# First batch's rotary work on VectorE, two ring fills on ScalarE, an earlier stack read, and later int8 weight transfers

**Trace summary.** The page is one execution under the profiler, slowest core; times in us unless marked ns, Lnnn a source line. Parts: engine busy times, 40 slices in busy tenths (PEclk is TensorE's granted clock), DMA queues, the critical chain, the costliest instruction groups (busy, mean ns, idle before and its releaser), DMA issues.

```text
span 839.4 us, 13815 instructions
## 1 busy us (share of the span) xinstructions
PE 693.8 (83%) x4513; PEld 518.7 (62%) x4513; DVE 515.2 (61%) x1202; ACT 445.2 (53%) x928; POOL 495.4 (59%) x732
## 2 busy tenths in 40 slices
PE   6289888798888998687999989979858667999967
PEld 4266556565467877575656656645536546789946
DVE  2665676476375444376666754784626573799925
ACT  3355755655664563526678557545543512577514
POOL 5948888866767777835547457475572540255520
PEclk9599999898999998899999989997968678799989
DMA  5794574561270001353647536684546110245453
GB/s 164 216 267 111 130 180 119 142 133 41 77 126 1 1 15 48 120 83 113 178 95 177 154 69 163 181 200 128 155 147 164 52 57 19 90 140 158 147 217 121
DMA packets 55885, 102.82 MB, mean 122 GB/s; under 512 B 9796, under 2 KB 23880, under 8 KB 54696
## 3 DMA queue, kind: packets, MB, share of 16 engines
q1 hardware_dynamic: 42928, 73.09, 34.2%
q0 software_dynamic: 8416, 23.30, 9.5%
q10 hardware_dynamic: 4472, 5.54, 2.0%
HBM read 49.60 MB, written 45.01 MB: 113 GB/s over the span
## 4 chain that ended last, share of the span: by engine, by line
PE 45%; POOL 21%; DVE 13%; issue 9%; ACT 7%; DMA 2%; ACTq 1%; SPq 0%; POOLq 0%; DVEq 0%
PE ps L2079 5%; PE ps L2036 5%; PE ps L2475 5%; PE ps L2062 4%; PE ps L1920 4%; POOL prob L861 3%; POOL fT L911 3%; PE ps L2492 3%; DVE negmax L1516 3%; PE ps L2203 3%; PE ps L1941 3%; POOL rstd L845 2%; DVE den L1524 2%; PE ps L2058 2%; POOL swap_sb L815 2%
## 5 line engine op out<-in xcount | busy, mean ns | idle before, releaser
L1516 DVE TENSOR_REDUCE negmax<-ps 128x2 fp32r<-128x512 f32 (+4 forms) x304 | 186.5, 625 | 119.2 <-PE ps L2036 116.1
L2036 PE MATMUL ps<-kT,qT 127*128 127x192 f32 (+5 forms) x512 | 161.7, 386 | 0.0
L1176 ACT ACTIVATE prob<-ps 128x512 f32<-128x512 f32 (+1 forms) x192 | 94.7, 524 | 69.5 <-PE ps L2062 68.2
L861 POOL TENSOR_SCALAR_AFFINE_SELECT prob<-prob 128x512 f32<-128x512 f32 (+1 forms) x192 | 113.1, 618 | 0.0
L2036 PEld LDWEIGHTS ps<-kT,qT 127*128 127x128 f32 (+1 forms) x512 | 100.2, 210 | 2.9
L2079 PE MATMUL ps<-prob,v_aug 128*32 128x256 f32 (+4 forms) x1024 | 81.8, 429 | 10.4 <-POOL prob L861 8.8
L1172 ACT ACTIVATE prob<-ps 128x384 f32<-128x384 f32 (+1 forms) x128 | 65.3, 546 | 42.0 <-PE ps L2058 41.1
L1029 POOL DMA_INDIRECT token_y<-ys_sb,y_row x47 | 45.2, 961 | 71.6 <-DVE ys_sb L1875 71.0
L2062 PE MATMUL ps<-qT,kT 128*128 128x512 f32 (+3 forms) x256 | 76.1, 354 | 5.8 <-ACT prob L1176 5.7
L1189 ACT ACTIVATE x_all<-x_all,shift,rstd 128x256 f32<-128x256 f32 x48 | 28.8, 600 | 87.1 <-POOL shift L848 87.1
L2029 PE MATMUL ps<-band,ident_b 128*128 128x384 bf16 (+1 forms) x128 | 49.6, 388 | 24.9 <-DMA kT<-stack_k 18.1
(11 more groups left out here) (238 smaller groups left out, 1637.6 us busy)
## 6 DMA issues: line engine op xcount, KB each, us to landing
stack_q<-hi_sb SPq DMA_DIRECT2D x16, 512.0 KB, 3.0
turned_o<-oT SPq DMA_DIRECT2D x32, 256.0 KB, 2.1
stack_k<-hi_sb SPq DMA_DIRECT2D x12, 512.0 KB, 3.6
qT<-stack_q SPq DMA_DIRECT2D x16, 384.0 KB, 4.7
qT<-stack_q SPq DMA_DIRECT2D x32, 192.0 KB, 4.6
kT<-stack_k SPq DMA_DIRECT2D x32, 192.0 KB, 5.0
xs_sb<-slot_x SPq DMA_DIRECT2D x47, 129.0 KB, 2.1
w_sb<-in_w POOLq DMA_DIRECT2D x16, 352.0 KB, 3.2
```

The source lines that it names most:

```text
L861: ins = pool.affine_select(out=sel, in_=sel, compare_op=ALU.is_ge, fill=0.0, base=base, pattern=[[0, GH], [sign, hi_q - lo_q]], channel_mu ...
L1176: act.activation(prob1[:, part % PROB_BUFS, i % GH, 0:cols], ps[:, bank, 0:cols], ACT.Exp, scale=SCALE).then_inc(exped[1].sem, 1)
L1516: dve.tensor_reduce(out=negmax[:, g % 2, t, j * m:(j + 1) * m], in_=ps[:, k % 2, 0:m * n].rearrange("p (h n) -> p h n", n=n), axis=AX.X, o ...
L2036: ins = pe.matmul(dst[:, jj, :], qT[l][r][0:RAW_ROWS[l], k if l == 0 else k % 2, t * P:(t + 1) * P], kT0[r][0:RAW_ROWS[0], k0:k0 + n] if l ...
```

**Starting point.**

| what | value |
|---|---|
| time, median of 3 runs | 836.18 us (832.57 to 836.73) |
| profiled execution | 841.2 us, span 839.4 us |
| mean granted TensorE clock | 0.906 |
| TensorE, DVE, ACT, GpSimd busy | 83%, 61%, 53%, 59% |
| first block copied out by ACT (begins) | 14.30 us |
| low half of the first q block written (issued) | 28.33 us |
| first final score (step 2) | 55.28 us |

**Computes.**

```python
def _L0_attn_ref(x, wq, wk, wv, wo, sink):            # x: (4, 512, 256)
    q = (x @ wq).reshape(B, T, 16, 16).transpose(0, 2, 1, 3)
    k = (x @ wk).reshape(B, T, 4, 16).transpose(0, 2, 1, 3)
    v = (x @ wv).reshape(B, T, 4, 16).transpose(0, 2, 1, 3)
    q, k = _apply_rope(q, cos, sin), _apply_rope(k, cos, sin)
    att = einsum(q, repeat(k, 4)) * hd ** (-0.5) + sink
    att = jax.nn.softmax(where(|i - j| <= 64, att, -inf))
    return einsum(att, repeat(v, 4)).reshape(B, T, C) @ wo
def _L0_ffn_ref(x, w_gate, w_up, w_down, s_gate, s_up, s_down):   # int8, 256 x 1024 x 256
    return (silu(x @ w_gate * s_gate) * (x @ w_up * s_up)) @ w_down * s_down
x = _layernorm(x + _L0_attn_ref(x, ...))
x = _layernorm(x + _L0_ffn_ref(x, ...))
x = _layernorm(x + _L1_attn_ref(x, ...))              # 4 x 512 tokens, causal, rotary
x = _layernorm(x + _L1_ffn_ref(x, ...))               # 16 experts, top 2, one shared
```

**Patch.** DVE does all three rotary operations and the low half for the first batch's three blocks, which GpSimd shared before. ACT, and no more GpSimd, fills rings 2 and 3, and its order around the weights' high halves is changed. The read of group 0's k stack is issued ahead of q's, and group 1's stack is read before block q1 is written. GpSimd issues the three int8 weight transfers inside the attention loop, at s = 6, 7 and 8, and not ahead of it. TensorE does 40 matmuls on an unused bank ahead of attention instead of 4.

```diff
--- before.py
+++ after.py
@@ -602,12 +602,12 @@
                 else:
                     sp.wait_ge(zeroed.sem, RING_READY[r])
                 if l == 0:
-                    written(0, N_KINDS[0] * b)
-                    written(0, N_KINDS[0] * b + 1 + gg // 2)
                     q_rows = q_dram[0][b, gg // 2].rearrange("r (e l j) t -> l (r e) (j t)", e=HD, l=2)
                     k_rows = k_dram[0][b, 0].rearrange("r (e h) t -> h (r e) t", e=HD)
+                    written(0, N_KINDS[0] * b)
+                    sp.dma_start(kT0[r][0:STACKED, :].bitcast(F32), k_rows[gg]).then_inc(stacked[r][0].sem, 16)
+                    written(0, N_KINDS[0] * b + 1 + gg // 2)
                     sp.dma_start(qT0[r][0:STACKED, :, :].bitcast(F32), q_rows[gg % 2]).then_inc(stacked[r][0].sem, 16)
-                    sp.dma_start(kT0[r][0:STACKED, :].bitcast(F32), k_rows[gg]).then_inc(stacked[r][0].sem, 16)
                     return
                 written(1, N_KINDS[1] * b + gg // 2 * 2)
                 written(1, N_KINDS[1] * b + gg // 2 * 2 + 1)
@@ -643,12 +643,13 @@
             write(0, 0)
             write(0, 1)
             read(0, 0)
+            read(0, 1)
             write(0, 2)
 
             def stream(l):
 
                 for s in range(STEPS_OF_ATTENTION):
-                    if s + 1 < ALL_G:
+                    if s + 1 < ALL_G and (l == 1 or s >= 1):
                         read(l, s + 1)
                     if s >= 4:
                         o_read_in(l, s - 4)
@@ -750,16 +751,10 @@
             then(pool.tensor_copy(ident_r[:], ident[:]))
             assert n_made[0] == MADE_EARLY
 
-            def ring_of(r):
-
-                pool.tensor_copy(kT0[r][:], k_col0[:].to_broadcast([P, T]))
-                pool.tensor_copy(qT0[r][:], q_col[:, r * GH:(r + 1) * GH].unsqueeze(2).to_broadcast([P, GH, T])).then_inc(rings_high.sem, 1)
-
-            def load_ffn_weights():
-
-                pool.dma_start(wg_sb[:], w_gate.bitcast(I8).rearrange("(k p) n -> p k n", p=P)).then_inc(w_int8.sem, 16)
-                pool.dma_start(wu_sb[:], w_up.bitcast(I8).rearrange("(k p) n -> p k n", p=P)).then_inc(w_int8.sem, 16)
-                pool.dma_start(wd_sb[:], w_down.bitcast(I8).rearrange("(k p) n -> p k n", p=P)).then_inc(w_int8.sem, 16)
+            def load_ffn_weight(i):
+
+                dst, w = ((wg_sb, w_gate), (wu_sb, w_up), (wd_sb, w_down))[i]
+                pool.dma_start(dst[:], w.bitcast(I8).rearrange("(k p) n -> p k n", p=P)).then_inc(w_int8.sem, 16)
 
             def rest_of_constants():
 
@@ -806,8 +801,6 @@
             def rotated(l, n):
 
                 pool.wait_ge(*raw_put[l].ge(n + 1))
-                if n < 2:
-                    pool.wait_ge(tables_in.sem, 16)
                 if n >= 2:
                     pool.wait_ge(*lo_put[l].ge(n - 1))
                 pool.tensor_tensor(out=rope_sb[:, n % 2, :], in0=raw_sb[:, n % 2, :], in1=rot[:, 0, :],
@@ -875,14 +868,7 @@
                     pool.wait_ge(*v_made[1].ge(TT // 2))
                 pool.dma_start(w13_sb[:, e, :, :], w13[:, e, :, :]).then_inc(w13_in.sem, 16)
 
-            for n in range(N_KINDS[0]):
-                rotated(0, n)
-                if n >= 1:
-                    block_low(0, n - 1)
-            block_low(0, 2)
-            ring_of(2)
-            ring_of(3)
-            load_ffn_weights()
+            pool.wait_ge(*lo_put[0].ge(N_KINDS[0]))
             biases()
             for s in range(STEPS_OF_ATTENTION):
                 g, c = s - 2, split_chunk(s)
@@ -904,6 +890,8 @@
                     rstd_of(0, t)
                 if s == 3:
                     rest_of_constants()
+                if 6 <= s < 9:
+                    load_ffn_weight(s - 6)
 
             def down_low(n):
                 m = n % NI
@@ -1206,21 +1194,30 @@
                 act.activation(xF[b % 2][:, 0, :, t % NT * P:(t % NT + 2) * P], ps[:, bank, :].rearrange("p (k q) -> p k q", k=KC),
                                ACT.Copy).then_inc(xf_hi.sem, 1)
 
+            def ring_of(r):
+
+                act.wait_ge(made.sem, MADE_EARLY)
+                act.activation(kT0[r][:], k_col0[:].to_broadcast([P, T]), ACT.Copy)
+                act.activation(qT0[r][:], q_col[:, r * GH:(r + 1) * GH].unsqueeze(2).to_broadcast([P, GH, T]), ACT.Copy
+                               ).then_inc(rings_high.sem, 1)
+
             head_high(0, 0, 7)
             head_high(0, 2, 6)
             raw = (wqkv0, wo0, wqkv1, wo1)
             for i in range(1, 4):
                 act.dma_start(w_raw[i][:], raw[i].rearrange("(k p) n -> p k n", p=P)).then_inc(w_in[i].sem, 16)
-            for n in range(N_KINDS[0]):
-                if n == 2:
-                    v_copy0(0, 3)
-                block_out(0, n, n)
-                if n >= 1:
-                    block_high(0, n - 1)
-            block_high(0, 2)
+            block_out(0, 0, 0)
+            block_out(0, 1, 1)
+            block_high(0, 0)
+            v_copy0(0, 3)
+            block_high(0, 1)
+            block_out(0, 2, 2)
             for i, dst in ((1, wo_s[0]), (2, wqkv_s[1]), (3, wo_s[1])):
                 act.wait_ge(w_in[i].sem, 16)
                 act.activation(dst[:, 0, :, :], w_raw[i][:], ACT.Copy).then_inc(w_hi.sem, 1)
+            ring_of(2)
+            block_high(0, 2)
+            ring_of(3)
 
             for s in range(STEPS_OF_ATTENTION):
                 g = s - 2
@@ -1603,18 +1600,42 @@
                 after(dve.tensor_reduce(out=slot_f[:], in_=hot[:], axis=AX.X, op=ALU.add))
                 dve.tensor_copy(slot[:, turn * NT:(turn + 1) * NT, :], slot_f[:]).then_inc(slotted.sem, 1)
 
+            def first_rotated(n):
+
+                dve.wait_ge(*raw_put[0].ge(n + 1))
+                if n == 0:
+                    dve.wait_ge(tables_in.sem, 16)
+                if n >= 2:
+                    dve.wait_ge(*lo_put[0].ge(n - 1))
+                dve.tensor_tensor(out=rope_sb[:, n % 2, :], in0=raw_sb[:, n % 2, :], in1=rot[:, 0, :],
+                                  op=ALU.mult).then_inc(cosd[0].sem, 1)
+                dve.tensor_tensor(out=swap_sb[:, n % 2, :], in0=swap_sb[:, n % 2, :], in1=rot[:, 1, :],
+                                  op=ALU.mult).then_inc(sined[0].sem, 1)
+                rope(0, n)
+
+            def first_low(n):
+
+                dve.wait_ge(*hi_put[0].ge(n + 1))
+                if n >= 2:
+                    dve.wait_ge(*stack_put[n % 2][0].ge(32 * (n // 2)))
+                dve.tensor_tensor(out=lo_sb[:, n % 2, :], in0=rope_sb[:, n % 2, :], in1=hi_sb[:, n % 2, :].bitcast(F32),
+                                  op=ALU.subtract).then_inc(lo_put[0].sem, 1)
+
             head_low(0, 0, 7)
             head_low(0, 2, 6)
             dve.wait_ge(made.sem, MADE_EARLY)
             ring_of(0)
-            rope(0, 0)
-            rope(0, 1)
+            first_rotated(0)
+            first_rotated(1)
+            first_low(0)
+            first_low(1)
             ring_of(1)
-            rope(0, 2)
             for i, dst in ((1, wo_s[0]), (2, wqkv_s[1]), (3, wo_s[1])):
                 dve.wait_ge(w_hi.sem, i + 1)
                 dve.tensor_tensor(out=dst[:, 1, :, :], in0=w_raw[i][:], in1=dst[:, 0, :, :].bitcast(F32),
                                   op=ALU.subtract).then_inc(w_lo.sem, 1)
+            first_rotated(2)
+            first_low(2)
 
             for s in range(STEPS_OF_ATTENTION):
                 blocks, before, b, projs, inv = blocks_of(0, s), blocks_of(0, s - 1), turned_batch(s), proj_tiles(0, s), inverted_chunk(0, s)
@@ -2117,7 +2138,7 @@
             for n in range(N_KINDS[0]):
                 block_of(0, n, n)
             v_turn0(0, 3)
-            keep_clock(4)
+            keep_clock(40)
             pe.wait_ge(made.sem, MADE_EARLY)
 
             def summed_by(l, s):
```

**After the run.** The kernel needs nearly the same time, 0.46% less.

The change makes the kernel a little faster: 832.18 us against 837.12 us (medians of 20 runs each). The ratio of the two, estimated from the single runs, is 0.9954 with a 95% interval of 0.9936 to 0.9973: 3.9 us (2.3 to 5.4 us), 0.46%. The two medians lie 4.9 us apart, within that interval. One of the changed kernel's 20 runs, of 1039.52 us, was a slow one and doesn't enter the ratio. Timed again later, the changed kernel took 830.51 us against 834.21 us, ratio 0.9952 (0.9922 to 0.9982).

The account below looks back on a forecast made before the run. The first batch's serial chain was taken to set attention's start. Gains of 6.3 and 1.5 us less 1.5 us gave 6.3 us, with less crowded transfers 7 us: 829.0 us, between 824.0 and 834.0 us; faster by over 0.5% 0.76.

Parts of the forecast that it names:

- The chain of the first batch: Ahead of attention: with rotation on DVE at 0.7 us an operation, TensorE starts 6.3 us earlier, at about 31 us.
- The forecast's account of the old chain: Before attention: ACT copies, GpSimd multiplies twice at 1.29 us, DVE adds in 1.66 us, ACT rounds, GpSimd subtracts, in series.
- The two transfer steps: Between q0's low half and TensorE's start: the write keeps its 2.2 us, the read's landing its 6.6 us.
- The clock term: Attention steps 0 and 1: 40 idle matmuls fill 18 to 28 us, and a warm TensorE gains 1.5 us.
- The price of the late weights: Inside attention: three weight issues, 2.65 us together, move to a stretch where GpSimd is busy; about 1.5 us lost.
- The forecast's way to a slower kernel: Steps 7 to 9: weights delay small transfers and masks several us a step, idle matmuls cost clock; about 838 us; slower 0.04.
- Less crowding in the opening: Opening of attention: less crowded transfers add a little, taking the gain from 6.3 to 7 us.
- The path to the end: After the opening: later steps have no clock of their own, so the earlier start reaches the kernel's end.

**Why the prediction was partly right and partly wrong.**

**The main cause.** The change gains where the first batch's rotation is taken off GpSimd: from ACT's first raw copy to TensorE's first raw score the kernel before took 21.0 to 21.7 us in three traces, the changed one 14.7 to 15.0 us in two, 6.5 us less. It gives back 2.5 us in one place: from the seventh to the ninth group's output 30.0 to 30.3 us became 32.6 to 32.7 us. There a DVE add of 0.92 us became one of 5.83 us, which began while the third int8 weight transfer was in flight; with the three transfers six steps later and all else as changed the add took 0.93 us and the stretch 30.48 us, so 2.2 us of the 2.5 us went with the transfers' place, part of them by a higher clock (see what stays open). Over the whole first attention the means differ by 4.7 us (212.9 and 208.2 us). The measured change is 3.9 us (2.3 to 5.4 us) by the ratio of the runs, and 4.9 us between the medians, 837.12 and 832.18 us.

**The chain of the first batch: right in size, partly by luck.** The forecast was 0.7 us for each operation once DVE has them and GpSimd is silent, the low half of block q0 about 6.4 us earlier, an unchanged time for its write and for the read's landing, and TensorE 6.3 us earlier. The operations took 0.69 us, and the add that took 1.66 us beside a busy GpSimd took 0.69 us. The Trainium skill, SBUF — State Buffer, "Who interferes with whom", has a DVE instruction with two SBUF inputs contend with a GpSimd instruction that reads SBUF; the trace agrees, 1.66 us against 0.69 us for the same add.

Counted from the raw copy, the low half's write was issued after 12.8 us before and after 6.2 us now, 6.6 us less. Shorter operations are only part of that. GpSimd had done the two products of block q1 before q0's low half, which so began 2.96 us after its block was rounded (24.09 to 27.05 us); on DVE it begins 0.04 us after. The forecast's account of the old chain doesn't name this wait. The two transfer steps then missed in opposite directions: from the issue of the write to that of the q read it took 2.2 us before and 3.5 us now, and from there to TensorE's start 6.0 to 6.7 us before and 5.0 to 5.3 us now. That the chain became 6.5 us shorter, as forecast, is thus in part luck. No run puts the rotation, the ring fills or the read order back alone, so the shares of these parts are read from the timelines and not shown by experiment.

**The clock term: wrong.** The forecast counted 1.5 us for 40 idle matmuls that keep TensorE warm; they were to last until 28 us. They ran at a granted clock of 1.00 and ended at 25.26 us. TensorE then stood idle for 4.41 us for the first q stack, and the granted clock over the first 6 us of step 0 was 0.56, against 0.51 in the profile before, so mostly the lower level of 1.2 GHz. With 4 idle matmuls in their place it was 0.59, and the ratio to the kernel before was 0.9956 (0.9932 to 0.998) against 0.9954. No gain shows in the traces; the times alone could not rule out 1.5 us. The size was not absurd: of three executions of the kernel before, the one that began step 0 at 0.74 took 34.48 us from there to the first output, and the two at 0.50 and 0.51 took 36.91 us. The step that failed is that the matmuls would bring such a start about.

**The price of the late weights: sign right, size and mechanism wrong.** The forecast took 1.5 us off for three issues, 2.65 us together, on a busy GpSimd. With the issues replaced by GpSimd operations of 0.81 us and the weights sent early, the seventh to the ninth group took 31.65 us, 0.34 us more than the 31.31 us without any: GpSimd's time is nearly free there, one trace each. What costs is the DVE add of two SBUF tiles that begins 4.85 us after the third issue, before that transfer has landed (5.5 us after its issue), and then waits until the last masks of GpSimd's unbroken row of work. It took 5.83 to 5.86 us in all four traces with the weights at s = 6, 7 and 8, and 0.92 to 0.95 us in all seven with them elsewhere. With the GpSimd operations in place of the issues, GpSimd stood at the same microsecond as in the changed kernel and the add still took 0.95 us. The move of the weights alone, put into the kernel before, made it slower: 837.0 us against 832.96 us, ratio 1.0053 (1.0024 to 1.0081). The forecast's way to a slower kernel had the transfers hold up small transfers and GpSimd's masks, by several us a step. The masks ran undisturbed (2.17 us for four); held up was a DVE add, once.

The same section of the Trainium skill calls the shared port pair of DVE and GpSimd a lock held for a whole instruction. By that rule the add would wait for one mask, 0.54 us by the 2.17 us for four (an estimate). With the GpSimd operations in place of the issues it took 0.95 us, which fits; with the transfer it was passed over by two groups of masks and a subtraction, some nine GpSimd operations by an estimate from their times, so the lock for one instruction doesn't account for it. Why the turn passes DVE by is not shown by these runs. A transfer in flight is not the whole condition: this one landed 0.65 us into the add, so most of the wait lies behind it, and with the weights sent ahead of attention an add that began at 44.96 us, 0.6 us before the third transfer landed and beside a single GpSimd operation, took 1.38 us, as without a transfer (1.39 to 1.41 us).

**Less crowding in the opening: next to nothing.** The forecast added 0.7 us for it. From the first raw score to the first output the means are 36.1 us before and 35.8 us after, and the clock covers that difference: in the nine traces without a wait for a late stack the stretch took 34.4 to 34.5 us at a mean granted clock of 0.95, 34.9 to 35.1 us at 0.93, and 36.6 to 36.9 us at 0.87 or 0.88. At 0.95 it took 34.48 us with the weights in the opening and 34.36 us without, so their absence is worth about 0.1 us there (an estimate from one trace of each). The transfers do crowd once the opening is shorter: with the weights sent ahead of attention in the changed kernel, TensorE waited 2.14 us for a q stack in step 2, the stretch took 39.03 us, and the kernel was no faster than the changed one (829.11 us against 832.96 us for the kernel before, ratio 0.9962, and 0.9954 for the change) though its long add was gone.

**The sum and the chances.** Two steps failed, the clock term (1.5 us forecast, nothing found) and the price of the late weights (1.5 us forecast, 2.5 us found, by a mechanism not foreseen); with 0.4 us less in the stretch to the first output they take the 7 us down to about 4.1 us (6.5 + 0.3 - 2.5 gives 4.3 us). The measured 832.18 us lies inside the range of 824 to 834 us, but the most weight was on a gain over 0.5%, and it was 0.46% by the ratio. The path to the end carried the gain as said: the rest of the kernel took 606.5 to 609.3 us before and 607.2 to 607.4 us after.

**What stays open.** With the weights six steps later and all else as changed, the trace had no long add and a first attention of 204.05 us, 4.2 us below the changed kernel's mean; 2.2 us of these lie from the seventh to the ninth output, and 1.5 us ahead of the first output, where the two kernels are the same. Yet its time was 828.1 us against 832.88 us, ratio 0.9955 (0.9931 to 0.9978), no better than the change's 0.9954. So the stall is shown in the sections of the traces, and in the time only by the weights' move in the kernel before; that its removal from the changed kernel gives 2.2 us back in the median isn't shown. Nor is the wait separated from the clock: from the seventh to the ninth output TensorE's mean granted clock was 0.84 in both traces of the changed kernel and 0.89 with the weights six steps later. With the GpSimd operations in place of the issues it was 0.84 too, without the long add, and the stretch took 31.65 us, 1.0 us less than in the changed kernel; with the weights ahead of attention and nothing in their place it took 31.31 us at 0.90, 1.3 us less. So between 1.0 and 2.2 us of the 2.5 us vanish with the long add, and the larger figure holds a higher clock. One trace each, and a rest of the kernel that varies by itself (below), leave room for both.

**What to carry to other kernels.**

Moving work from GpSimd to an engine that then runs alone pays for the shorter operation, for the contention that ends (here 1.66 us fell to 0.69 us), and for the queue that the last link no longer stands in (here 2.96 us behind another block's products). As far as these traces go, a large transfer issued by GpSimd is best placed where no DVE operation on two SBUF tiles begins in its flight while GpSimd has a long row of work without a gap; look along DVE's timeline for one operation that took several times its usual length. Idle matmuls that ended 4.41 us before the data came kept no clock for what followed: close the gap or leave them out.

**What the runs showed of the hardware beyond what was expected.**

- A DVE add of 128 x 512 with both operands in SBUF, begun 0.65 us before a 1 MB transfer issued by GpSimd had landed, took 5.83 us, most of it after the landing, and GpSimd's masks ran undisturbed meanwhile (2.17 us for four, and 2.61 to 2.62 us for the four among which the add went in). The same add at the same start without the transfer took 0.95 us.
- The transfer's data moved late: issued at 126.12 us, most of its packets moved from 128 to 131 us. The DMA view of that stretch in the changed kernel (the last figure sums the packets' times as a share of the stretch, and passes 100% where they overlap):

```profile
DMA packets 1044, 1.13 MB, mean 375 GB/s; under 512 B 16, under 2 KB 992, under 8 KB 1042
...
q0 software_dynamic: 992, 1.00, 193.1%
```

- Identical code varies by more than this change is worth. ACT's first raw copy began between 12.65 and 15.51 us in three executions of the kernel before, and from the sixteenth output to the end the eleven traces took 603.2 to 610.5 us, although nothing there was edited (603.2 us with GpSimd operations in place of the issues, 610.5 us with 4 idle matmuls); TensorE's granted clock over the whole span went from 0.906 to 0.932 in them. A single pair of traces gives the price of a section, not that of the whole.
